# Masked product and layer norm: a longer run of short products of zeros, transposes first from the second batch on, one cast moved to GpSimd, and the last rows shared anew

**Profiler page.** One profiled execution on the slowest core, in us unless ns is written; L12 is line 12 of the kernel. 1 busy time (PEld: TensorE's weight loads), 2 busy tenths in 40 slices (PEclk: granted clock), 3 DMA queues, 4 the chain that ended last, 5 costly groups with the idle time before them and its releaser, 6 DMA issues.

```text
span 110.9 us, 3073 instructions
## 1 busy us (share of the span) xinstructions
PE 99.1 (89%) x1118; PEld 91.6 (83%) x1118; DVE 85.2 (77%) x254; ACT 84.5 (76%) x103; POOL 70.1 (63%) x135
## 2 busy tenths in 40 slices
PE   5969999998999999999999999999999999996000
PEld 4639999997898999999998999899999999996000
DVE  1034677548999999999999896989794999999600
ACT  0444758999969897979798978996979998778320
POOL 3000699006969899989998999895187049518720
PEclk9999999999999999999999999999999999999965
DMA  3999999999999999999999999999999999991450
GB/s 50 359 420 420 421 422 440 419 425 422 420 425 425 422 428 417 425 427 420 427 422 424 427 425 422 428 428 428 414 425 428 419 424 418 408 384 74 191 191 9
DMA packets 7794, 42.23 MB, mean 381 GB/s; under 512 B 865, under 2 KB 994, under 8 KB 4194
## 3 DMA queue, kind: packets, MB, share of 16 engines
q1 hardware_dynamic: 7344, 40.44, 88.1%
q10 hardware_dynamic: 434, 1.57, 3.6%
HBM read 37.81 MB, written 4.19 MB: 379 GB/s over the span
## 4 chain that ended last, share of the span: by engine, by line
PE 52%; DMA 27%; ACT 6%; POOL 5%; DVE 2%; issue 2%; SPq 1%; POOLq 0%; DVEq 0%
DMA adj_sb<-adj 27%; PE h_ps L689 19%; PE h_ps L743 8%; PE ids_t L667 8%; ACT bytes_of L548 6%; PE y_ps L702 5%; PE ids_t L658 4%; POOL x_sb L512 3%; DVE mask_t L875 2%; PE y_ps L743 2%; SPq L414 1%; PE spare L722 1%; PE h_ps L722 1%; PE y_ps L722 1%; PE other L722 1%
## 5 line engine op out<-in xcount | busy, mean ns | idle before, releaser
L548 ACT ACTIVATE bytes_of<-adj_sb,offset 128x2048 fp8e4<-128x2048 int32 x32 | 64.0, 2003 | 4.3 <-DMA adj_sb<-adj 3.8
L875 DVE TENSOR_SCALAR mask_t<-ids_t 128x1024 uint16<-128x1024 uint16 x62 | 40.0, 681 | 11.8 <-PE ids_t L658 10.9
L689 PE MATMUL h_ps<-mask_t,x_hi 128*128 128x256 bf16 (+1 forms) x200 | 25.5, 272 | 0.9 <-DVE mask_t L875 0.9
L689 PE MATMUL h_ps<-mask_t,x_lo 128*128 128x256 bf16 (+1 forms) x200 | 25.5, 272 | 0.0
L512 POOL TENSOR_SCALAR x_sb<-x_sb,rstd,shift 128x128 f32<-128x128 f32 x55 | 23.8, 449 | 0.9
L689 PEld LDWEIGHTS h_ps<-mask_t,x_hi 128*128 128x128 f16 x200 | 18.3, 100 | 3.5 <-DVE mask_t L875 1.7
L465 POOL TENSOR_TENSOR x_sb<-x_sb,bias_sb 128x1024 f32<-128x1024 f32 x6 | 14.3, 2380 | 10.7 <-ACT bias_sb L609 10.3
L689 PEld LDWEIGHTS h_ps<-mask_t,x_lo 128*128 128x128 f16 x200 | 19.3, 100 | 2.1
L667 PE MATMUL ids_t<-ident,bytes_of 128*128 128x128 bf16 x224 | 18.6, 226 | 0.1
L667 PEld LDWEIGHTS ids_t<-ident,bytes_of 128*128 128x128 bf16 x224 | 17.2, 148 | 0.7 <-ACT bytes_of L548 0.5
L459 POOL TENSOR_TENSOR x_lo<-x_sb,x_hi 128x1024 f16<-128x1024 f32 x5 | 10.7, 2143 | 7.2 <-ACT x_hi L561 6.9
(11 more groups left out here) (102 smaller groups left out, 107.8 us busy)
## 6 DMA issues: line engine op xcount, KB each, us to landing
adj_sb<-adj SPq DMA_DIRECT2D x28, 1024.0 KB, 24.6
adj_sb<-adj SPq DMA_DIRECT2D x8, 512.0 KB, 10.1
out<-x_sb SPq DMA_DIRECT2D x7, 512.0 KB, 21.3
x_sb<-x SPq DMA_DIRECT2D x5, 512.0 KB, 24.1
x_sb<-x ACTq DMA_DIRECT2D x3, 512.0 KB, 7.5
out<-x_sb SPq DMA_DIRECT2D x2, 256.0 KB, 3.2
w_sb<-weight SPq DMA_DIRECT2D x1, 64.0 KB, 6.0
bias_row<-bias ACTq DMA_DIRECT2D x1, 0.5 KB
```

The costliest lines, as they stand in the source:

```text
L548: nc.scalar.activation(bytes_of[:, at % ROOM].rearrange("p n t -> p t n"), adj_sb[:, slot, 2 * k:2 * k + 2, :], ACT.Square, scale=SLOPE, b ...
L689: last = nc.tensor.matmul(h_ps[g.bank][:, to], part[:, g.b % 2, j, :], mask_t[:, g.b % 2, j, cols], start=(j == 0 and part is x_hi), stop= ...
L875: nc.vector.tensor_scalar(mask_t[:, b % 2, :, u * P:(u + 1) * P].bitcast(UINT16), ids_t[bank_of(turn)][:, :, :].bitcast(UINT16), 1 << bit, ...
```

**Old kernel.**

| what | value |
| --- | --- |
| time, median of 3 runs | 112.62 us (112.59 to 112.67) |
| the profiled execution's own time | 112.82 us |
| its span | 110.9 us |
| TensorE busy | 99.1 us (89%) |
| VectorE busy | 85.2 us (77%) |
| ScalarE busy | 84.5 us (76%) |
| GpSimd busy | 70.1 us (63%) |
| read from HBM | 37.81 MB |
| written to HBM | 4.19 MB |

**Reference program.**

```python
# x: (8, 1024, 128) float32; adj: (8, 1024, 1024) int32 of zeros and ones, symmetric, ones on the diagonal
# weight: (4, 128, 128) float32; bias: (128,) float32
def gnn(x, adj, weight, bias):
    rel_ids = arange(1, 5)
    masks = (adj[None] == rel_ids[:, None, None, None]).astype(x.dtype)
    h = einsum('rbnm,bmd->rbnd', masks, x)
    y = einsum('rbnd,rdo->bno', h, weight)
    return y + bias

def layernorm(x, eps=1e-5):
    m, v = mean(x, -1), var(x, -1)
    return (x - m) / sqrt(v + eps)

out = layernorm(x + gnn(x, adj, weight, bias))
```

**Patch.** Six things change. (1) At the outset 44 products of zeros with 128 columns stand in for 20 with 256. (2) For the pairs of the second batch that are done while the first is multiplied, the transposes come ahead of both products and not between them. (3) The cast of the second batch's x to x_hi is GpSimd's and no longer ScalarE's. (4) The last search on VectorE is cut in three, and its parts stand between earlier operations; the search over row maxima comes one group earlier, and the reciprocal for the set full is offered ahead of a mask. (5) Of the set full GpSimd normalises two units and not four, and ScalarE six, two of them after the root of rb. (6) VectorE's last copy, the flag for the second pass, waits for all rows to be normalised.

```diff
@@ GpSimd
             def split_hi(b):
                 pool.wait_ge(s_x[b], 16)
-                pool.wait_ge(s_prod, last_group_of(b - 2) + 1)
-                pool.wait_ge(s_rm, b - 1)
+                if b >= 2:
+                    pool.wait_ge(s_prod, last_group_of(b - 2) + 1)
+                    pool.wait_ge(s_rm, b - 1)
                 nc.gpsimd.tensor_copy(x_hi[:, b % 2], x_sb[:, b]).then_inc(s_hi, 1)
...
                 if b + 1 < B - 2:
-                    if b:
-                        split_hi(b + 1)
+                    split_hi(b + 1)
                     split_lo(b + 1)
...
             roots(full)
-            normalise(full, full.units[:4])
+            normalise(full, full.units[:2])
             roots(ra)
@@ ScalarE
-                    if n == 0 and g.index == 1:
-
-                        split_hi(1, slice(0, J), s_x[1], s_hi)
...
             root(ra)
-            normalise(full, full.units[4:]).then_inc(s_aside, 1)
+            normalise(full, full.units[4:])
             root(rb)
+            normalise(full, full.units[2:4]).then_inc(s_aside, 1)
             normalise(ra, ra.units[2:]).then_inc(s_aside, 1)
@@ TensorE
-            idle_turns(20, 2)
+            idle_turns(44, 1)
...
-                elif pair_no(b, k) < FIRST_PACKED + 2:
-
-                    products(g, units, x_hi)
-                    transpose_pair(b, k)
-                    products(g, units, x_lo)
                 else:
                     transpose_pair(b, k)
@@ VectorE
-            def find():
-
+
+            def find_largest():
                 dve.wait_ge(s_check, B * PAIRS)
                 nc.vector.tensor_reduce(odd[:, 2:3], squares[:, :], AX.X, ALU.max).then_inc(s_odd, 1)
+
+            def find_wrong():
                 dve.wait_ge(s_odd, 3)
                 nc.vector.tensor_scalar(wrong[:, :], odd[:, 2:3], 2.0 * N * MIDDLE + 4.0, None, ALU.is_gt).then_inc(s_wrong, 1)
+
+            def find():
                 dve.wait_ge(s_far, 2)
                 dve.wait_ge(s_wrong, 1)
...
-                if g.index == LAST - 1:
+                if g.index == LAST - 2:
                     find_far()
...
             statistics(a)
+            offer_guess(r)
             mask_unit(e.b, e.first)
             sum_rows(a2)
-            offer_guess(r)
+            find_largest()
             statistics(a2)
             combine(ra, a2, ra.units)
             sum_rows(c)
+            find_wrong()
             statistics(c)
             combine(rb, c, c.units)
             offer_guess(ra)
             statistics_of_sum(e)
+            find()
             combine(rb, e, e.units)
             statistics_of_sum(d)
             combine(rb, d, d.units)
-            find()
...
             dve.wait_ge(s_count, 1)
+
+            dve.wait_ge(s_norm, len(sets))
+            dve.wait_ge(s_aside, 3)
             nc.vector.tensor_copy(again[:, :], ids_t[1][0:1, 0, 0:2].bitcast(FP32)).then_inc(s_again, 1)
```

**Forecast.** Bounds: the adjacency stream from about 3 to 94 us, then a tail of short dependent operations. Start about 0, last store about 1.0 us earlier (106.07 - 105.1), full's later store little: 111.6 us, range 111.1 to 112.1 us.

**Effect.** The kernel now needs 2.6% less time.

The kernel after takes 109.74 us (109.57 to 109.88, 4 runs) and the kernel before 112.65 us (112.59 to 112.94, 4 runs). The ratio is 0.9737, with a 95% interval from 0.9712 to 0.9761: 2.9 us faster, where 1.0 us was forecast (111.6 us, range 111.1 to 112.1 us). The profiled execution took 109.88 us, its span is 108.1 us.

The account below looks back on a forecast made before the run.

Parts of the forecast that it names:

- the start would be worth nothing: At the outset: TensorE's saving of about 0.5 us near 26.54 us would not reach the end; worth about 0.
- the load at 69.4 us: Load landing after 24.7 us in a full queue; ScalarE's check starts on it at once, so an earlier TensorE only waits.
- the last row would be ready about 1 us earlier: In the tail: ScalarE finishes last at about 105.1 us, so the last store starts about 1.0 us earlier than 106.07 us.
- 102.9 + 0.84 + 3 x 0.42: ScalarE's tail: root of rb at 102.9 us, two extra units costing 0.84 us, three more units of 0.42 us.
- storing the set full 1 us later costs little: At the end: the store of full comes 1 us later, which costs it little; no size given.
- The feared way to the slower side: At the end: ScalarE's extra units and the waiting flag delay every engine's exit, 112.9 us; slower by over 0.2%, chance 0.06.
- The other half of that fear: At the end: ScalarE's extra units and the waiting flag push the stores together; part of the 112.9 us case.

**Why the prediction was wrong.**

The direction was right and the size was wrong: 1.0 us was forecast and 2.9 us came. The 2.9 us are two things: the last store is issued 1.2 us earlier, and it lands 1.6 us sooner after its issue, since no instruction packet falls amid it any more. The prediction had the first and took the second, the time from issue to landing, as fixed.

**What was missing: an instruction packet amid the last store.** This is the main cause of the miss. The kernel before sets its flag for the second pass at 104.73 us, some 1.3 us ahead of the last row. 2.8 us later, at 107.5 us, a packet of 16 KB of instructions starts on one of the 16 DMA engines, lasts 1.4 us, and that engine's nine packets of the last store come about 2 us after all others. The program waits for them: the last 256 KB landed 4.3 us after their issue. In the kernel after such a packet starts at 107.8 us, but the store has ended by then, and landed 2.7 us after its issue. Between the two kernels the flag hardly moved, since it waits for rows that come earlier (104.73 and 104.88 us); it is the store that moved ahead of the packet. The packet of the kernel after lasts to about 109.2 us, past the end of the span at 108.1 us, so it is the store's data that the program waits for and not the packet. With the flag's wait alone put into the kernel before, and not a row ready earlier, the kernel took 110.59 us for 112.20 us, 1.6 us less, and the last store landed in 2.2 us. With the flag set 2.9 us earlier in the kernel after, it took 111.28 us for the same 112.20 us, and about 2.0 us of the gain were lost. These two settle the cause. The Trainium skill, "Runtime: NRT & Kernel Launch", section "Instruction fetch mechanics", has it that a sequencer refills its instructions in blocks of 16 KiB over a DMA queue of its own, and that a taken branch to a page outside the window forces such a fetch; the trace agrees as far as it goes, with one packet of 16 KB that starts 2.4 to 2.9 us behind the flag in every trace, wherever the flag was put. That it is the branch over the second pass that asks for the packet is inferred from this following, and no run took the branch away. The Trainium skill, "DMA: Bandwidth & Descriptors", section "Queues, rings and completion order", says that each DMA engine takes turns between its queues, one whole packet at a time; the trace agrees, since behind a packet of 1.4 us the nine packets of one engine's share came late and no others.

**That the start would be worth nothing held.** The prediction said that transposes ahead of products save TensorE 0.5 us near 26 us, and that a full queue of loads takes it back. Between 25 and 30 us TensorE was busy 5.00 us for 4.49 us; between 30 and 35 us it gave 0.28 us of it back to VectorE, whose masks it then waited for; and ScalarE waited 1.5 us for loads between 40 and 97 us, and not 0.9 us. It began its last check at 94.08 us for 93.88 us. The three changes of the start alone gave 111.99 us for 112.20 us, which can't be told from no change. The reason is shown less well than the outcome: the load at 69.4 us that the prediction leaned on is not on the chain of the kernel after, and with the start alone TensorE gave nothing back between 30 and 40 us and ScalarE waited 1.1 us for loads. By which step the 0.5 us are lost stays open.

**That the last row would be ready about 1 us earlier held, and it was sized a little too small.** The last row was forecast for 105.1 us, on ScalarE (its own terms, 102.9 + 0.84 + 3 x 0.42, give 105.0 us), and came there at 104.76 us for 106.07 us before. The last store was forecast 1.0 us earlier, and was issued 1.2 us earlier. The changes of the tail, without the start and without the flag's wait, gave 109.32 us for 112.20 us: with the rows earlier the store also escapes the instruction packet, whether the flag waits or not, and without the wait only just: the packet started at 106.6 us, as the store's data ended. So the flag's wait explains none of the gain beside the earlier rows, and 1.6 us of it without them.

**That storing the set full 1 us later costs little is likely a second step that failed, by a smaller size.** With GpSimd normalising four units of full as before, in the kernel after, the ratio to the kernel before was 0.9688 and not 0.9737, about 0.5 us less by the medians. The later store puts 1 MB behind the last rows at about 400 GB/s, where 0.5 MB would do, and the last store landed in 2.7 us, for 2.2 us with the old share. The last row, too, was ready at 104.49 us and not at 104.76 us. The intervals just overlap, so the size is not firm, nor is its division between the two; what is firm is that the larger share of ScalarE brings nothing beside the earlier reciprocal. The landing, too, so gained 1.6 us and not more: the flag's wait alone took it from 4.3 to 2.2 us, and 0.5 us of that went to the later store of full.

**The feared way to the slower side was the wrong way round.** The prediction named the flag that waits for all rows as what could delay every engine's exit, to 112.9 us. Alone it made the kernel 1.6 us faster. The other half of that fear was in part right: the stores did come closer together, as the paragraph above has it.

**What to carry to other kernels.**

Look at what moves between the last store's issue and the end: if one sixteenth of a store comes late, look for an instruction packet in the same stretch, and try a later moment for what the packet follows, here a flag that the engines branch on. Where loads fill the queues to the end, as here, test a head start of the compute engines by itself before counting on it. And have bytes leave while the last rows are still computed: of what is stored with them, 0.5 MB more cost up to about 0.5 us here.

**What was not expected of the hardware.**

The last instruction packet of 16 KB lasted from 0.9 to 1.4 us, and not by whether a store was moving: 1.4 us amid a store in the kernel before and 0.9 us amid one with the start alone, 1.4 us with no data moving in the kernel after and 0.075 x 16 x 0.8 = 1.0 us so with the flag's wait alone. What sets its length isn't known. It delayed the store by more than its own length: the last store landed in 4.3 us with a packet of 1.4 us amid it and in 3.8 us with one of 0.9 us, for 2.2 us with none. Where the packet started just ahead of the last store, that store's issue on SyncE took 1.77 us and not 0.40 us.
